# Eight expert-weight slots paced by the row scatters, four row slots, and shared-expert tiles added two at a time

**Trace summary.** The page is one execution under the profiler, slowest core; times in us unless marked ns, Lnnn a source line. Parts: engine busy times, 40 slices in busy tenths (PEclk is TensorE's granted clock), DMA queues, the critical chain, the costliest instruction groups (busy, mean ns, idle before and its releaser), DMA issues. The chain is left out here.

```text
span 1095.2 us, 15114 instructions
## 1 busy us (share of the span) xinstructions
PE 932.8 (85%) x4913; PEld 644.2 (59%) x4913; DVE 601.8 (55%) x1376; ACT 238.5 (22%) x748; POOL 425.3 (39%) x343
## 2 busy tenths in 40 slices
PE   3899898978999999769999899797979698897970
PEld 2566565655766666567443477575756566574740
DVE  2686868677799999974999522121212221222210
ACT  1363637280411110113110021111111111011110
POOL 0552534443366666530060233343443343434422
PEclk9989898998999999969999999898989999898986
DMA  7200000020532222023040379788888788887843
GB/s 280 85 1 1 0 0 0 1 69 17 205 88 78 80 81 84 1 96 135 0 173 21 101 229 275 202 260 212 255 224 248 217 226 224 214 234 207 257 103 48
DMA packets 44686, 143.19 MB, mean 131 GB/s; under 512 B 7344, under 2 KB 11696, under 8 KB 35696
## 3 DMA queue, kind: packets, MB, share of 16 engines
q1 hardware_dynamic: 25392, 91.35, 24.1%
q0 software_dynamic: 15488, 37.76, 17.5%
q10 hardware_dynamic: 3776, 13.70, 3.3%
HBM read 114.36 MB, written 28.43 MB: 130 GB/s over the span
## 5 line engine op out<-in xcount | busy, mean ns | idle before, releaser
L1286 PE MATMUL ps<-arena 128*128 128x128 f32 (+4 forms) x2448 | 606.8, 403 | 75.6 <-DVE arena L1228 52.8
L1286 PEld LDWEIGHTS ps<-arena 128*128 128x128 f32 x2448 | 384.5, 194 | 242.7 <-issue 136.4
L532 POOL DMA_INDIRECT out<-arena,scatter_rows x64 | 100.7, 1573 | 243.6 <-DMA out<-arena,scatter_rows 186.7
L1242 DVE COPY scatter_rows<-slot_rows_u 128x1 uint32 (+1 forms) x64 | 9.8, 154 | 321.8 <-POOLq L531 249.7
L1286 PE MATMUL ps<-features_T,arena 128*128 (+2 forms) x640 | 115.2, 339 | 0.0
L577 ACT ACTIVATE arena<-ps 128x512 f32<-128x512 f32 (+1 forms) x137 | 78.5, 590 | 138.4 <-PE ps L1548 61.2
L1286 PEld LDWEIGHTS ps<-features_T,arena 128*128 128x128 f32 x640 | 84.2, 192 | 37.9 <-issue 37.9
L521 POOL DMA_INDIRECT arena<-token_rows,gather_rows x64 | 65.4, 1022 | 71.9 <-DVE gather_rows L1221 52.7
L430 POOL TENSOR_TENSOR arena<-arena 128x512 f32<-128x512 f32 x48 | 49.3, 1058 | 111.2 <-DVE arena L766 111.2
L731 ACT ACTIVATE arena<-ps 128x256 f32<-128x256 f32 x64 | 24.6, 384 | 284.0 <-PE ps L1286 277.0
L587 ACT ACTIVATE arena<-arena 128x128 f32<-128x128 f32 x192 | 74.0, 388 | 44.5 <-DVE arena L754 44.4
(11 more groups left out here) (167 smaller groups left out, 970.7 us busy)
## 6 DMA issues: line engine op xcount, KB each, us to landing
arena<-wexp SPq DMA_DIRECT2D x64, 1024.0 KB, 6.7
arena<-toeplitz_rows SPq DMA_DIRECT2D x32, 256.0 KB, 3.1
arena<-ctxE SPq DMA_DIRECT2D x32, 192.0 KB, 3.2
residual<-x SPq DMA_DIRECT2D x4, 1024.0 KB, 5.5
token_rows<-arena SPq DMA_DIRECT2D x16, 256.0 KB, 2.2
arena<-suT ACTq DMA_DIRECT2D x1, 2048.0 KB, 7.7
arena<-sdT ACTq DMA_DIRECT2D x1, 2048.0 KB, 12.6
out<-residual ACTq DMA_DIRECT2D x1, 2048.0 KB, 7.6
```

The costliest lines, as they stand in the source:

```text
L532: pool.indirect_dma_start(out, bass.IndirectOffsetOnAxis(ap=idxs[:, s % 2:s % 2 + 1], axis=0), ysb[:, s % 2, :], None, compute_op=ALU.add) ...
L1286: ins = TE.matmul(out_ap, lhsT, rhs, start=(n == 0), stop=(n == len(pairs) - 1))
```

**Starting point.**

| | before |
|---|---|
| time, median of 3 (range) | 1096.05 us (1092.22 to 1098.37) |
| profiled execution: time, span | 1097.06 us, 1095.2 us |
| TensorE busy (mean granted clock) | 932.8 us, 85% (0.936) |
| GpSimd busy | 425.3 us, 39% |
| DMA over the span | 143.19 MB, 131 GB/s |
| DMA from slice 24 of 40 (630 us) on, busy tenths | 7 9 7 8 8 8 8 8 7 8 8 8 8 7 8 4 3 |

**Computes.**

```python
shared = relu2(x @ shared_up_w.T) @ shared_down_w.T
idx, w = router(x, gate_w, e_bias)                 # 6 experts of 64 for each token
xd = zeros((E, CAP + 1, D)).at[e_flat, slot].set(x[tok])
h  = relu2(einsum('ecd,eid->eci', xd, w1))
yd = einsum('eci,edi->ecd', h, w2)
routed = zeros((T, D)).at[tok].add(yd[e_flat, slot] * gate)
out = x_residual + shared + routed
```

**Modification.** The ring of weights has eight slots instead of four; two of the new ones lie in the upper half of the residual, once it is written out, and two in a region that the shared hidden units leave. A load waits for `scatter_begun`, a mark that GpSimd sets behind the instruction that writes a scatter's descriptors, six experts back. The rows wait in four slots instead of two. Two shared tiles are made of interleaved tokens (even and odd) and added as one transfer of 128 pieces of 4 KB, so that a group of 16 experts has 17 links instead of 18. At the start of the kernel eight loads move from the ScalarE queue to the sync queue.

```diff
-        NW = 4
-        wring = carve([NW, 2048], at=16896)
+        NW, AHEAD = 8, 6
+        wfixed = carve([4, 2048], at=16896)
+        UE, NY = 8, 4
+        GROUP = 2 * UE
+        LINKS = GROUP + 1
-        ysb = carve([2, D])
+        ysb = carve([NY, D])
-        ytile = carve([D], at=0)
+        ytile = carve([2, D], at=0)
+        wlow = carve([2, 2048], at=2048)
+        whigh = X[:, NT // 2:, :].rearrange("p (k t) d -> p k (t d)", k=2)
+        wring = [wfixed[:, k, :] for k in range(4)] + [whigh[:, k, :] for k in range(2)] + [wlow[:, k, :] for k in range(2)]
...
+            load(wq, "wq", w_loaded)
+            load(wkv, "wkv", w_loaded)
...
-                    sp.wait_ge(y_filled[(s - NW) % UE], i + (s // NW + 1))
-                    sp.wait_ge(gates_ready, 1)
-                    sp.dma_start(wring[:, s % NW, :], a["wexp"][ds((i * UE + s) * P, P), :])\
-                      .then_inc(wexp_loaded[s % NW], 16)
...
+            for s in range(UE):
+                if s == 4:
+
+                    sp.wait_ge(upper_written, 16)
+                if s == 6:
+                    sp.wait_ge(full[FS.bank(("dn", 1, 3))], FS.filled(("dn", 1, 3)))
+                if s >= AHEAD:
+                    sp.wait_ge(scatter_begun, s - AHEAD + 1)
+                load_expert(s, 0)
+            with sp.Fori(1, E // UE) as i:
                 for s in range(UE):
 
+                    sp.wait_ge(scatter_begun, i * UE + (s - AHEAD + 1))
+                    load_expert(s, i)
...
+                pool.indirect_dma_start(out, bass.IndirectOffsetOnAxis(ap=idxs[:, s % NY:s % NY + 1], axis=0),
+                                        ysb[:, s % NY, :], None, compute_op=ALU.add).then_inc(added, 16)
+
+                if before is not None:
+                    pool.wait_ge(scatter_begun, i * UE + s)
+                G.tensor_tensor(begun_mark[:], minus_half[:, 0:1], minus_half[:, 0:1], ALU.mult).then_inc(scatter_begun, 1)
+
+            def scatter_tiles(j):
+                pool.wait_ge(tile_ready, j + 2)
+                pool.wait_ge(added, j * (16 * LINKS) + 16 * (GROUP - 1))
                 pool.sem_inc(scatter_landed, 1)
+                pool.indirect_dma_start(out.rearrange("(r g) d -> r (g d)", g=2),
+                                        bass.IndirectOffsetOnAxis(ap=idxt[:, 0:1], axis=0),
+                                        ytile.rearrange("p g d -> p (g d)"), None, compute_op=ALU.add)\
+                    .then_inc(added, 16)
...
+            def group(j, more):
+                for r in range(GROUP):
+                    n = r + 1
+                    if n == GROUP - 1:
+                        scatter_tiles(j)
+                    if n < GROUP:
+                        scatter(n % UE, j * 2 + n // UE, j * (16 * LINKS) + 16 * (n if n < GROUP - 1 else n + 1))
+                    elif more:
+                        scatter(0, j * 2 + 2, j * (16 * LINKS) + 16 * LINKS)
+                    if more or r < UE:
+                        gather(r % UE)
...
+                rows = [x3T[:, c, T // 2:T].rearrange("p (j t g) -> p j t g", t=P, g=2)[:, ds(j, 1), :, g]
+                        .rearrange("p j t -> p (j t)") for c in range(DC)]
```

More of the change, by code:

```diff
@@ L96, in program @@
         idxg = sb("gather_rows", [P, 8], u32)
-        idxs = sb("scatter_rows", [P, 2], u32)
+        idxs = sb("scatter_rows", [P, 4], u32)
         idxt = sb("tile_scatter_rows", [P, 1], u32)
-        tile_rows = sb("tile_rows", [P, NT // 2])
+        tile_rows = sb("tile_rows", [P, NT // 4])
+        begun_mark = sb("begun_mark", [P, 1])
         AREA = 34400
@@ L195, in program @@
         hid = carve([2, SHD // P, D], at=0)
-        UE = 8
+        UE, NY = 8, 4
+        GROUP = 2 * UE
+        LINKS = GROUP + 1
         xg = carve([UE, XW], at=8192)
@@ L201, in program @@
         hsq = carve([2, 2, P])
-        ysb = carve([2, D])
-        ytile = carve([D], at=0)
+        ysb = carve([NY, D])
+        assert place[0] <= 16896, place[0]
+        ytile = carve([2, D], at=0)
         htile = carve([SHD // P, P])
+        wlow = carve([2, 2048], at=2048)
+        whigh = X[:, NT // 2:, :].rearrange("p (k t) d -> p k (t d)", k=2)
+        wring = [wfixed[:, k, :] for k in range(4)] + [whigh[:, k, :] for k in range(2)] + [wlow[:, k, :] for k in range(2)]
         ps = ctx.enter_context(nc.psum_tensor("ps", [P, NBANK, 512], f32))
@@ L257, in program @@
         y_filled = [sem(f"expert_out_slot{k}_filled") for k in range(UE)]
-        y_ready = [sem(f"expert_rows{k}_ready") for k in range(2)]
+        y_ready = [sem(f"expert_rows{k}_ready") for k in range(NY)]
         hsq_ready = sem("expert_hidden_ready")
@@ L263, in program @@
         scatter_landed = sem("scatter_landed")
+        scatter_begun = sem("scatter_descriptors_written")
         out_written = sem("result_rows_begun")
+        upper_written = sem("upper_result_rows_begun")
         names = []
@@ L344, in _, with load @@
             sp.dma_start(X[:, 0:4, :], a["x"][0:4 * P, :].rearrange("(t p) d -> p t d", p=P)).then_inc(x_loaded, 16)
+            def load(dst, name, s):
+                sp.dma_start(dst, a[name]).then_inc(s, 16)
+            load(wq, "wq", w_loaded)
+            load(wkv, "wkv", w_loaded)
+            load(rope, "rope", tables_loaded)
+            load(bias, "bias", tables_loaded)
+            load(bo, "bo", tables_loaded)
+            load(wo, "wo", tables_loaded)
+            load(kpad[:, P:], "kern", small_loaded)
+            load(dcol[:], "skip", small_loaded)
             for s in (*empt, *conv_used, *conv_filled, *y_filled, *y_ready, hsq_ready, tile_ready):
                 sp.sem_inc(s, 1)
-            sp.sem_inc(scatter_landed, 3)
+            sp.sem_inc(scatter_landed, 5)
             sp.sem_inc(conv_done, 2)
@@ L383, in _, with load_expert @@
             sp.dma_start(xrows[0:T, D:XW].rearrange("(t p) c -> p t c", p=P), W).then_inc(gates_written, 16)
-            with sp.Fori(0, E // UE) as i:
-                for s in range(UE):
-                    sp.wait_ge(y_filled[(s - NW) % UE], i + (s // NW + 1))
-                    sp.wait_ge(gates_ready, 1)
-                    sp.dma_start(wring[:, s % NW, :], a["wexp"][ds((i * UE + s) * P, P), :])\
-                      .then_inc(wexp_loaded[s % NW], 16)
-            sp.wait_ge(added, 16 * (E + NT // 2))
+            def load_expert(s, i):
+                sp.dma_start(wring[s], a["wexp"][ds((i * UE + s) * P, P), :]).then_inc(wexp_loaded[s], 16)
+            for s in range(UE):
[7 more added lines that the diff above has]
+            with sp.Fori(1, E // UE) as i:
+                for s in range(UE):
+                    sp.wait_ge(scatter_begun, i * UE + (s - AHEAD + 1))
+                    load_expert(s, i)
+            sp.wait_ge(added, 16 * (E + NT // 4))
         @block.gpsimd
@@ L400, in _ @@
             G.memset(kpad[:, 0:P], 0.0)
-            G.iota(tile_rows[:], [[P, NT // 2]], base=T // 2, channel_multiplier=1, allow_small_or_imprecise_dtypes=True)
+            G.iota(tile_rows[:], [[P, NT // 4]], base=T // 4, channel_multiplier=1, allow_small_or_imprecise_dtypes=True)
             G.drain()
@@ L526, in scatter @@
             def scatter(s, i, before):
-                pool.wait_ge(y_ready[s % 2], i * (UE // 2) + (s // 2 + 2))
+                pool.wait_ge(y_ready[s % NY], i * (UE // NY) + (s // NY + 2))
                 if before is not None:
@@ L531, in scatter @@
                     pool.sem_inc(scatter_landed, 1)
[L532 to L537, removed]
-                pool.sem_inc(scatter_landed, 1)
-                pool.indirect_dma_start(out, bass.IndirectOffsetOnAxis(ap=idxt[:, 0:1], axis=0),
-                                        ytile, None, compute_op=ALU.add).then_inc(added, 16)
@@ L542, in _ @@
-            last = E // UE - 1
+                pool.indirect_dma_start(out, bass.IndirectOffsetOnAxis(ap=idxs[:, s % NY:s % NY + 1], axis=0),
[6 more added lines that the diff above has]
+                pool.wait_ge(added, j * (16 * LINKS) + 16 * (GROUP - 1))
+                pool.sem_inc(scatter_landed, 1)
+                pool.indirect_dma_start(out.rearrange("(r g) d -> r (g d)", g=2),
+                                        bass.IndirectOffsetOnAxis(ap=idxt[:, 0:1], axis=0),
+                                        ytile.rearrange("p g d -> p (g d)"), None, compute_op=ALU.add)\
+                    .then_inc(added, 16)
@@ L543, in _ @@
+            last = E // GROUP - 1
             for s in range(UE):
                 gather(s)
-            pool.wait_ge(out_written, 16 * 3)
+            pool.wait_ge(upper_written, 16)
+            pool.wait_ge(out_written, 16 * 2)
             scatter(0, 0, None)
[L548 to L554, removed]
@@ L555, in _ @@
-            for s in range(UE - 1):
-                scatter(s + 1, last, last * (16 * (UE + 1)) + 16 * (s + 1))
-            scatter_tile(last)
+            def group(j, more):
[9 more added lines that the diff above has]
```

(68 more changed lines are left out.)

**Effect.** Run time went down by 5.1%.

The changed kernel takes 1037.01 us (median; 1033.26 to 1045.77) against 1094.13 us before: ratio 0.9492, 95% interval 0.9417 to 0.9566, some 57 us less. The profiled execution has a span of 1031.0 us and took 1033.26 us.

What follows compares the result with a forecast made beforehand. The prediction took GpSimd's chain of adding transfers to bound the expert stage: 464 us falls to 391, but TensorE's 400 plus 17 allows only 417, 47 less, trimmed to 40 for near limits: 1056 us, between 1030 and 1088.

Steps and rivals of the forecast that it cites:

- a chain of adding transfers: Expert stage, GpSimd: each adding transfer waits for the one before to land; 72 links about 464 us, forecast 391 us.
- part of each link is contention with weight loads: Expert stage: a link takes 6.45 us, 5.2 with no weights moving; about 1.2 us is contention with other transfers.
- a head start: Expert links: weights asked for only after a scatter's descriptors are written; the remaining expert links put at 5.7 us.
- Fewer links: Shared tiles: eight tile links become four of twice the bytes, put at 6.5 us each.
- TensorE as the limit that takes gain back: Expert stage: about 400 us of TensorE's own work plus 17 us of links after it, 417 us, 47 us less.
- The two limits: Expert stage: the chain at 391 us and TensorE's work with the links after it at 417 us.
- the further allowance for three limits close together: Expert stage: with chain, TensorE and DMA limits so near, the 47 us gain is lowered to 40 us.
- The third limit: Expert stage: DMA engines 0.83 busy, about 385 us, so they must also run closer to full.
- The loads at the start, put at nothing: Kernel start: the loads moved between queues were forecast to change nothing.
- The rival: Expert links: load behind each scatter drags out its gather and landing; links 7.0 us, total 1108 us; slower given 0.07.

**Why the prediction was nearly right, and where its sum was off.**

**The main cause: the weights now come behind the rows.** The prediction said that a chain of adding transfers bounds the expert stage, that part of each link is contention with weight loads, and that a load signalled behind the scatter's descriptors gives the rows a head start. That held. In the profile the landing of the rows fell from 5.64 to 5.03 us in the mean (from 5.2 to 4.8 in the median), and the mean link, over the stage from first scatter to end, from 6.37 to 5.92 us. What an expert link takes beyond its landing did not change: from 640 us on 0.82 us in the mean before, 0.81 after. The proof is the pair of runs that move the signal alone. With it raised just ahead of the scatter's instruction, everything else kept, the kernel took 1088.27 us and the rows landed in 5.9 us; behind it, 1037.01 us and 4.8 us. Put into the kernel before with no other part of the change, the signal gave 1068.31 us, 25 us less, with rows landing in 4.9 us. Whichever is asked for first lands sooner: with the load ahead of the rows, the rows take 5.9 us, the load 5.0 to 5.1 and the gather behind them 4.9; with the load behind the rows and beside the gather, they take 4.8, 5.6 to 6.0 and 6.5. Only the rows have somebody waiting at once: a gather is issued some seven experts ahead of the rows just added.

The Trainium skill, in "DMA: Bandwidth & Descriptors", section "Queues, rings and completion order", says that an engine takes turns between the queues that have work, a packet at a time. By that alone rows and weights would share the engines. The runs agree that each slows the other: a load ahead of the rows adds 1.1 us to their landing, a load behind them adds 1.6 us to the gather's. That it pays to be first is not in that rule; the pair of runs shows it.

**Fewer links: right, and worth its full price.** Eight tile links became four. The links of two tiles took 6.8 to 6.9 us and one 8.7 (forecast 6.5). With the tiles added one by one again the kernel took 1058.75 us, 21.7 us more.

**The step that failed: TensorE as the limit that takes gain back.** The prediction had the chain at 391 us and TensorE at 417 us, 400 of its own work and 17 behind it, and let TensorE decide. Both sums were mis-sized. The chain took 402.4 us, since an expert link takes 5.83 us ((402.4 - 29.1) / 64) and not 5.7. TensorE's own work in the stage was 363.8 us and not 400, and 27 us and not 17 followed its last product: 391 and not 417. Of the 36 us too many, some 19 were a share read from one stretch: 86.85 of 100 us was put to all 464 us, also to the end of the stage, where TensorE has no work and which the sum adds once more as the 17; from first scatter to end the kernel before has 380.6 us of it. The other 17 went with the clock. The same work (2108 and 2109 instructions) took 380.6 us before, at a mean granted clock of 0.94, and 363.8 after, at 0.98; by an estimate from these rows the clock accounts for 15 or 16 of the 17 us. From 700 to 800 us, where the prediction read its share, the clock was 0.93, partly at 1.2 GHz; in the same stretch of the changed kernel TensorE had no gaps, and the clock was 1.00, 2.4 GHz throughout. A busy time measured at a lowered clock was taken for work that can't shrink.

The two limits do lie close: of the 375 us from the first scatter to its last product TensorE stood idle for 11. That four more links cost 21.7 us with the same work on TensorE shows that the chain sets the end. With the chain's 391 us as the limit the forecast would have been too low by 11 us in the stage; with TensorE's it was too high, and the further allowance for three limits close together made it more so. 40 us were forecast, 57 measured; the range of 1030 to 1088 us was wide enough to hold either limit.

The third limit, the DMA engines at 0.83 busy or 385 us, was no fixed amount either: in the changed kernel they were 0.90 busy between 640 and 980 us, and over the stage 0.84 of 402.4 us, about 338.

**The loads at the start, put at nothing, were worth something like 5 us.** With weights and tables queued behind the tokens on one queue, VectorE starts at 7.55 us and not at 12.45. In the six traces with this order the first scatter begins at 625.3 to 631.2 us, in the two without it at 633.3 and 636.4. TensorE's granted clock between 480 and 500 us has a part in the 7.7 us between the two profiled executions (0.87 against 0.55); it varies from 0.68 to 0.96 among the other runs and doesn't follow the order of the loads. No run changes these loads alone.

**The rival.** It had the load behind the scatter drag out both the gather and the landing of the same link, to 7 us. Half of it happened: the gather was dragged out, the landing was not. Links near 7 us are what the load ahead of the rows gives (6.75 us).

**The sum.** In the two traces the stage is 56.4 us shorter: 34 us from the expert links (6.37 to 5.83 us each) and 22 from the tile links (eight took 51.3 us, four 29.1). The runs agree, though they were made on two different kernels and need not add up: the signal alone gave 25 us on the kernel before, and single tiles cost the changed kernel 21.7. With some 5 us at the start that is 52 of the 57 us. With a ring of four the changed kernel took 1041.78 us, 5 us more and within the scatter of the runs; with two row slots 1038.33 us.

**Why the signal is worth 25 us in one kernel and 48 to 51 in the other.** The signal moved back to TensorE's product, or ahead of the rows, cost the changed kernel 48 and 51 us, with links of 6.70 and 6.75 us, longer than the 6.37 us before. In the kernel before, the loads follow TensorE's product and fall at all distances from the rows. The newest load was issued between 3.5 us ahead of the scatter's start and 1 us behind it in 43 of the 55 expert links from 640 to 1040 us, and their rows land in 5.90 us in the mean; those of the other 12 in 4.73. With the signal just ahead of the rows all 47 links from 640 to 980 us have a load so near, and the mean is again 5.90. So the kernel before was partly in the good order already, and the one with the signal ahead of the rows never. On the other side, the signal alone on the kernel before leaves the chain waiting for rows in 8 cases (29.8 us; 1 case and 3.0 us in the changed kernel), and what an expert link takes beyond its landing grows from 0.82 to 0.96 us. Which part of the changed kernel (ring, row slots) cures that is open: each was taken out alone, and alone neither is clearly missed.

**What to carry to other kernels.**

Where a chain of small transfers, each waiting for the last to land, runs beside large loads that nobody waits for yet, signal the load from behind the small transfer's descriptors; this order alone was worth 25 us on the kernel before and 51 us on the changed one. Then shorten the chain by links, even if each carries more bytes: twice the bytes took 6.8 us in three cases of four, two links of a single tile 11.4. Before a busy engine is named the next limit, read its granted clock: here 381 us of busy time at a mean clock of 0.94 became 364 us at 0.98.

**What the runs showed of the hardware.**

An adding transfer of 128 pieces of 4 KB landed in 6.1 us (median) and one of 128 pieces of 2 KB in 4.8, so the second 2 KB cost 1.3 us. Of the 4.8 us, 1.6 are the instruction that writes the descriptors; no scatter of any run here landed in less than 4.4 us.

The Trainium skill, in "DMA: Bandwidth & Descriptors", section "Anatomy of one DMA — SWDGE (gpsimd) path", puts a transfer at about 2.0 us and its bytes at 436 GB/s. An estimate from that page for 256 KB is 2.6 us. The least landing seen, 4.4 us, is 1.8 us more; the 1.6 us of the issuing instruction would nearly fill that gap, but no run here shows how much of them the page's 2.0 us already holds.

At the start, 1 MB of tokens alone at the head of one queue was used at 7.55 us, and at 12.45 us with the weights asked for at the same moment on a second queue.
